# State-space stage: rows of B and C split in PSUM with minus identity, three C products on GpSimd

**Profile.** The page is one execution under the profiler, slowest core; times in us unless marked ns, Lnnn a source line. Parts: engine busy times, 40 slices in busy tenths (PEclk is TensorE's granted clock), DMA queues, the critical chain, the costliest instruction groups (busy, mean ns, idle before and its releaser), DMA issues. The chain is left out here.

```text
span 5693.6 us, 82351 instructions
## 1 busy us (share of the span) xinstructions
PE 4820.1 (85%) x24074; PEld 2653.9 (47%) x24074; DVE 4222.1 (74%) x6579; ACT 3083.2 (54%) x5281; POOL 3258.8 (57%) x2347
## 2 busy tenths in 40 slices
PE   5898888988888778997878899975997799985996
PEld 1333333333333343444434555543886355543885
DVE  5999999999999386034856788866885566666885
ACT  5666666666666355334545678752331577752331
POOL 3989889898898254213624444436333555646343
PEclk8999999999999999999989999987998899997997
DMA  2233433332222000200001333302564343312665
GB/s 84 90 114 124 133 126 125 130 108 87 86 89 80 7 0 0 90 0 0 0 7 26 98 96 91 90 19 83 187 192 157 83 97 98 97 30 81 190 195 177
DMA packets 209609, 508.04 MB, mean 89 GB/s; under 512 B 32592, under 2 KB 57552, under 8 KB 197840
## 3 DMA queue, kind: packets, MB, share of 16 engines
q1 hardware_dynamic: 190096, 464.92, 26.4%
q0 software_dynamic: 18176, 37.79, 1.8%
q10 hardware_dynamic: 960, 0.79, 0.1%
HBM read 381.73 MB, written 121.63 MB: 88 GB/s over the span
## 5 line engine op out<-in xcount | busy, mean ns | idle before, releaser
L396 POOL TENSOR_TENSOR mamba_bu<-mamba_du,mamba_b_all 128x1024 f32<-128x1024 f32 x512 | 1198.3, 2357 | 180.2 <-PE psum L490 164.5
L667 DVE TENSOR_TENSOR_SCAN mamba_bu<-psum,mamba_bu 128x512 f32<-128x512 f32 x1024 | 1188.8, 1204 | 66.9 <-POOL mamba_bu L396 32.8
L490 PE MATMUL psum<-mamba_bu,consts 128*128 128x512 f32 x2048 | 961.2, 592 | 0.0
L599 ACT ACTIVATE psum<-mamba_delta,A 128x510 f32<-128x510 f32 x1024 | 682.7, 683 | 383.5 <-DVE mamba_bu L667 370.2
L1982 POOL DMA_INDIRECT results<-ffn_moe_y_rows,ffn_moe_row_of x312 | 302.1, 968 | 484.6 <-DVE ffn_moe_y_rows L2139 404.0
L490 PEld LDWEIGHTS psum<-mamba_bu,consts 128*128 128x128 f32 x2048 | 391.4, 191 | 343.6 <-issue 325.4
L2074 ACT ACTIVATE ffn_moe_act<-ffn_moe_act 128x512 f32<-128x512 f32 x344 | 216.8, 630 | 610.3 <-DVE ffn_moe_act L2103 610.3
L673 DVE TENSOR_TENSOR mamba_bu<-mamba_bu,psum 128x1024 f32<-128x1024 f32 x448 | 535.9, 1196 | 2.7 <-PE psum L475 0.5
L2538 POOL TENSOR_TENSOR loc_q_bd<-loc_q_max,weights_l1a 128x512 fp32r<-128x512 f32 x256 | 274.9, 1102 | 356.6 <-DVE loc_q_max L2794 348.7
L2538 POOL TENSOR_TENSOR cau_q_bd<-cau_q_max,weights_l1b 128x512 fp32r<-128x512 f32 x256 | 258.2, 1040 | 237.0 <-DVE cau_q_max L2794 165.1
L2785 DVE TENSOR_REDUCE cau_top<-psum 128x2 f32<-128x512 f32 (+1 forms) x384 | 258.5, 691 | 178.9 <-PE psum L2608 161.9
(11 more groups left out here) (444 smaller groups left out, 11258.9 us busy)
## 6 DMA issues: line engine op xcount, KB each, us to landing
mamba_b_all<-b_rows SPq DMA_DIRECT2D x256, 512.0 KB, 4.4
ffn_moe_w_gu<-gate_up_parts SPq DMA_DIRECT2D x78, 1024.0 KB, 5.2
pairs<-empty_rows SPq DMA_DIRECT2D x16, 2112.0 KB, 9.8
ffn_moe_got<-pairs SPq DMA_DIRECT2D x78, 264.0 KB, 3.0
ffn_moe_w_down<-in_l_moe SPq DMA_DIRECT2D x78, 256.0 KB, 2.7
mamba_c_rows<-b_rows SPq DMA_DIRECT2D x32, 512.0 KB
qk_rows<-loc_qk SPq DMA_DIRECT2D x16, 1024.0 KB, 7.2
ffn_moe_back<-results SPq DMA_DIRECT2D x32, 512.0 KB, 4.7
```

What stands on the lines that cost most here:

```text
L396: nc.gpsimd.tensor_tensor(bu[:, J % BU, :, :], du[:, q % 2, :, :], b, ALU.mult).then_inc(bu_ready, 1)
L490: last = nc.tensor.matmul(ysum[:, h, :], mem.ident, bu[:, J % BU, h, :], start=False, stop=(n == NST - 1), skip_group_check=True)
L599: nc.scalar.activation(by_seq(dA[i % DECAYS])[:, :, 1:S], by_seq(delta[:, q % 2, h, :])[:, :, 1:S], ACT.Exp, scale=mem.A[:, q % 2, h * NST ...
L667: nc.vector.tensor_tensor_scan(bu[:, J % BU, h, :], dA[i % DECAYS], bu[:, J % BU, h, :], 0.0, ALU.mult, ALU.add).then_inc(scanned, 1)
```

**Old kernel.**

| what | value |
|---|---|
| median of three runs | 5706.63 us |
| the profiled execution's own time | 5695.56 us |
| its span in the profile | 5693.6 us |
| TensorE busy over the span | 85% |
| VectorE busy | 74% |
| ScalarE busy | 54% |
| GpSimd busy | 57% |
| state-space window, 260 to 1840 us: VectorE busy | 1532.93 of 1580 us |
| same window: GpSimd, TensorE, ScalarE busy | 1408.30, 1394.05, 1025.49 us |
| same window: products with B on GpSimd | 463, mean 2357 ns, so some 28.9 units |
| same window: the two subtractions on GpSimd | 29 each, means 1154 and 1162 ns |

**Reference program.**

```python
xz = x @ in_w.T
xc, z = jnp.split(xz, 2, axis=-1)
xct = lax.conv_general_dilated(xct, conv_w, (1,), [(D_CONV - 1, 0)], ..., feature_group_count=D_INNER) + conv_b[None, :, None]
xc = jax.nn.silu(jnp.transpose(xct, (0, 2, 1)))
x_dbl = xc @ xp_w.T
dt = x_dbl[..., :DT_RANK]
Bm = x_dbl[..., DT_RANK:DT_RANK + D_STATE]
Cm = x_dbl[..., DT_RANK + D_STATE:]
delta = jax.nn.softplus(dt @ dtp_w.T + dtp_b)
A = -jnp.exp(A_log)

def step(h, inp):
    u_t, d_t, B_t, C_t = inp
    dA = jnp.exp(d_t[..., None] * A)
    h = dA * h + (d_t * u_t)[..., None] * B_t[:, None, :]
    y = jnp.sum(h * C_t[:, None, :], axis=-1)
    return (h, y)
y = jnp.transpose(ys, (1, 0, 2)) + xc * Dskip
y = y * jax.nn.silu(z)
return y @ out_w.T
```

**Patch.** The rows of B and C are split in the PSUM bank in which x_dbl was made: TensorE adds minus identity times `first`, then minus identity times `second`, and ScalarE copies what is left to `parts`. The two subtractions on GpSimd go. The products with C on GpSimd are those of states 1, 6 and 11 instead of 2 and 7. The uses of the two work banks follow a fixed table, with one order in which they are made and another in which they are read. On TensorE and ScalarE the pieces of the next unit stand at other states. The tile `rest` goes and `minus16` is new; before the first unit ScalarE's pieces follow the same new order.

```diff
             nc.vector.tensor_scalar(mem.A[:, :, :], mem.A[:, :, :], -1.0, None, ALU.mult)
+            nc.vector.tensor_scalar(mem.minus16[:, :], mem.ident16, -1.0, None, ALU.mult)
...
-    POOLED_C = (2, 7)
+    POOLED_C = (1, 6, 11)
...
-        def front(q):
+        def made(q):
             return [("conv", q, 0), ("conv", q, 1), ("xdbl", q, 0), ("out", q - 2, 0), ("dt", q, 0), ("dt", q, 1), ("gate", q, 0), ("gate", q, 1)]
 
-        order = [use for q in range(UNITS + 2) for use in front(q) if 0 <= use[1] < UNITS]
-        position = {use: i for i, use in enumerate(order)}
+        def taken(q):
+            return [("conv", q, 0), ("conv", q, 1), ("out", q - 2, 0), ("dt", q, 0), ("xdbl", q, 0), ("dt", q, 1), ("gate", q, 0), ("gate", q, 1)]
+
+        BANK_OF = {("conv", 0): 0, ("conv", 1): 1, ("xdbl", 0): 0, ("out", 0): 1, ("dt", 0): 1, ("dt", 1): 0, ("gate", 0): 0, ("gate", 1): 1}
+
+        def counted(of):
+            return {use: i for i, use in enumerate(use for q in range(UNITS + 2) for use in of(q) if 0 <= use[1] < UNITS)}
+
+        position, position_read = counted(made), counted(taken)
+        last_in, before = {}, {}
+        for use in position:
+            bank_of_use = BANK_OF[use[0], use[2]]
+            before[use] = position_read[last_in[bank_of_use]] + 1 if bank_of_use in last_in else 0
+            last_in[bank_of_use] = use
+
+        def bank_for(use):
+
+            return work[BANK_OF[use[0], use[2]]]
...
-            def split_rest(q):
-                pool.wait_ge(first_ready, q + 1 + LEAD)
-                pool.sem_inc(PASSED[0], 1)
-                pool.wait_ge(work_read, position["xdbl", q, 0] + 1 + LEAD)
-                pool.sem_inc(PASSED[0], 1)
-                nc.gpsimd.tensor_tensor(rest[:, :], xdbl[:, :], first[:, :], ALU.subtract).then_inc(rest_ready, 1)
...
-            def split_last(q):
-                pool.wait_ge(second_ready, q + 1 + LEAD)
-                pool.sem_inc(PASSED[0], 1)
-                pool.wait_ge(rest_ready, q + 1 + LEAD)
-                pool.sem_inc(PASSED[0], 1)
-                pool.wait_ge(c_ready, C_UNIT * (q - 1) + LEAD)
-                pool.sem_inc(PASSED[0], 1)
-                nc.gpsimd.tensor_tensor(parts[:, q % 2, :], rest[:, :], second[:, :], ALU.subtract).then_inc(parts_ready, 1)
...
                     drive(q, n)
-                    if n == 11 and more:
-                        split_rest(q + 1)
-                    if n == 14 and more:
-                        split_last(q + 1)
                     if J >= LATE and by_pool(J - LATE):
                         weigh(J - LATE)
...
-                pe.wait_ge(work_read, position[use] - 1 + LEAD)
-                return work[position[use] % 2]
+                pe.wait_ge(work_read, before[use] + LEAD)
+                return bank_for(use)
...
+            def lessen(q, taken_part, ready):
+                pe.wait_ge(xdbl_read, q + 1 + LEAD)
+                pe.wait_ge(ready, q + 1 + LEAD)
+                nc.tensor.matmul(bank_for(("xdbl", q, 0)), mem.minus16[:, :], taken_part[:, :], start=False, stop=True,
+                                 skip_group_check=True).then_inc(lessened, 1)
+
             def project_dt(q, h):
                 to = claim(("dt", q, h))
-                pe.wait_ge(work_read, position["xdbl", q, 0] + 1 + LEAD)
+                pe.wait_ge(xdbl_read, q + 1 + LEAD)
                 nc.tensor.matmul(to, w["dtp_" + DIRS[q % 2]][0:RANK, h * 128:(h + 1) * 128], xdbl[0:RANK, :],
                                  start=True, stop=True).then_inc(work_ready, 1)
...
                     if n == 6 and q >= 1:
                         out(q - 1)
                     if more:
-                        if n in (7, 8):
-                            project_dt(q + 1, n - 7)
-                        if n in (11, 12):
-                            project_gate(q + 1, n - 11)
+                        if n == 7:
+                            lessen(q + 1, first, first_ready)
+                        if n == 8:
+                            project_dt(q + 1, 0)
+                            lessen(q + 1, second, second_ready)
+                        if n == 10:
+                            project_dt(q + 1, 1)
+                        if n in (12, 13):
+                            project_gate(q + 1, n - 12)
...
             def take_xdbl(q):
                 src = take(("xdbl", q, 0))
-                act.wait_ge(parts_ready, q + LEAD)
+                act.wait_ge(lessened, 2 * q + LEAD)
                 act.wait_ge(bc_stored, 16 * q + LEAD)
                 nc.scalar.activation(first[:, :], src, ACT.Identity, scale=w["from_64"]).then_inc(first_ready, 1)
-                nc.scalar.activation(xdbl[:, :], src, ACT.Identity).then_inc(work_read, 1)
+                nc.scalar.activation(xdbl[:, :], src, ACT.Identity).then_inc(xdbl_read, 1)
 
             def round_rest(q):
-                act.wait_ge(rest_ready, q + 1 + LEAD)
-                nc.scalar.activation(second[:, :], rest[:, :], ACT.Identity, scale=w["from_96"]).then_inc(second_ready, 1)
+                act.wait_ge(lessened, 2 * q + 1 + LEAD)
+                nc.scalar.activation(second[:, :], bank_for(("xdbl", q, 0)), ACT.Identity, scale=w["from_96"]).then_inc(second_ready, 1)
+
+            def take_parts(q):
+                act.wait_ge(lessened, 2 * q + 2 + LEAD)
+                act.wait_ge(c_ready, C_UNIT * (q - 1) + LEAD)
+                act.sem_inc(PASSED[0], 1)
+                nc.scalar.activation(parts[:, q % 2, :], bank_for(("xdbl", q, 0)), ACT.Identity).then_inc(parts_ready, 1)
+                act.wait_ge(parts_ready, q + 1 + LEAD)
+                act.sem_inc(work_read, 1)
...
-                    if n == 10 and q >= 1:
+                    if more and n == 8:
+                        take_xdbl(q + 1)
+                    if n == 9 and q >= 1:
                         out(q - 1)
                     if more:
                         if n == 9:
-                            take_xdbl(q + 1)
-                        if n in (10, 11):
-                            take_pre(q + 1, n - 10)
+                            round_rest(q + 1)
                         if n == 10:
-                            round_rest(q + 1)
+                            take_pre(q + 1, 0)
                         if n == 11:
+                            take_parts(q + 1)
+                            take_pre(q + 1, 1)
+                        if n == 12:
                             softplus_abs(q + 1)
-                        if n == 12:
                             softplus_exp(q + 1)
```

More of the change, by code:

```diff
@@ L274, in mamba @@
         parts = sb("parts", [2, T], BF16)
-        rest = sb("rest", [T])
         b_all = sb("b_all", [SLOTS, CHUNK, T])
@@ L281, in mamba @@
         ysum = mem.psum[:, 6:8, :]
-        (xpad_ready, work_ready, work_read, u_ready, z_ready, first_ready, rest_ready, second_ready, parts_ready, c_ready, soft_step, soft_ready, delta_ready, du_ready, bu_ready, dA_ready, scanned,
+        (xpad_ready, work_ready, work_read, u_ready, z_ready, xdbl_read, first_ready, lessened, second_ready, parts_ready, c_ready, soft_step, soft_ready, delta_ready, du_ready, bu_ready, dA_ready, scanned,
          weighed_vector, weighed_pool, summed, y_ready, zeroed, bc_stored) = ctx.enter_context(signals(
-            nc, "mamba", "xpad", "work", "work_read", "u", "z", "first", "rest", "second", "parts", "c_bc", "soft_step", "soft", "delta", "du", "bu", "dA", "scanned",
+            nc, "mamba", "xpad", "work", "work_read", "u", "z", "xdbl_read", "first", "lessened", "second", "parts", "c_bc", "soft_step", "soft", "delta", "du", "bu", "dA", "scanned",
             "weighed_vector", "weighed_pool", "summed", "y", "zeroed", "bc_stored"))
@@ L331, in _ @@
             for q in range(UNITS):
-                sp.wait_ge(work_read, position["xdbl", q, 0] + 1 + LEAD)
+                sp.wait_ge(xdbl_read, q + 1 + LEAD)
                 sp.dma_start(b_rows[q % 2], xdbl[32:32 + 2 * NST, :]).then_inc(bc_stored, 16)
@@ L335, in _ @@
                 sp.wait_ge(weighed_pool, len(POOLED_C) * (q - 1) + LEAD)
-                chosen = b_rows[q % 2, NST + POOLED_C[0]:NST + POOLED_C[1] + 1:POOLED_C[1] - POOLED_C[0], :]
+                chosen = b_rows[q % 2, NST + POOLED_C[0]:NST + POOLED_C[-1] + 1:POOLED_C[1] - POOLED_C[0], :]
                 sp.dma_start(c_rows[:, q % 2, :, :], chosen.unsqueeze(0).to_broadcast([D, len(POOLED_C), T])).then_inc(c_landed[q % 2], 16)
@@ L405, in weigh @@
                 nc.gpsimd.tensor_tensor(bu[:, J % BU, :, :], bu[:, J % BU, :, :], c, ALU.mult).then_inc(weighed_pool, 1)
-            split_rest(0)
-            split_last(0)
             step_size(0)
@@ L439, in convolve @@
                     claim(("conv", q, h))
-                to = by_seq(work[position["conv", q, h] % 2])
+                to = by_seq(bank_for(("conv", q, h)))
                 for k in (2 * half, 2 * half + 1):
@@ L504, in _ @@
             project_u(0)
```

(12 more changed lines are left out.)

**After the run.** New time over old: 1.0088, so slower.

The changed kernel takes 5755.66 us, the median of four runs (5751.70 to 5757.72), against 5707.08 us for the kernel before on the same chip: a ratio of 1.0088, 95% interval 1.0076 to 1.0100, or 48.6 us more. The profiled executions took 5753.71 and 5695.56 us.

A forecast was written before the change was run, and what follows sets the result against it. VectorE was taken to set the pace of the state-space stage. Per unit -1.1 (removed product) + 1.3 (late product) + 1.1 (Abs and Exp) = +1.3 us, times 31 units about +41 us: 5747 us, range 5712 to 5775.

The forecast's parts named there:

- The late product: TensorE makes the second step-size product after state 10's sums; ScalarE waits, delaying scan 12: 1.3 us of new VectorE idleness.
- The forecast's chain: State 9's product ends 920.94 us, then spread, four sums, second step-size product (924.06), ScalarE's copy, state 12's decay near 925.5.
- Abs and Exp between the decays of states 12 and 13: On ScalarE, 1.04 us each; scan 13 directly follows scan 12, and its decay comes 1.1 us late per unit.
- The removed product: One product with C per unit leaves VectorE: 1.11 us by start to start, alone saving about 36 us.
- Ln and Relu just fit: On ScalarE, the Ln and Relu behind Abs and Exp just fit under scan 13 and its product; no time added.
- The sum: Per unit -1.1 + 1.3 + 1.1 = +1.3 us, times 31 units about +41 us.
- GpSimd stays below VectorE: GpSimd swaps two 1.16 us subtractions for a 2.36 us product: about 49.5 of some 54.6 us per unit.
- The optimistic case: TensorE runs ahead, second step-size product ready before ScalarE asks; only removed product and part of Abs/Exp wait count: about 5675 us.

**Why the prediction was right, and which of its terms missed.**

The change moved one product with C per unit from VectorE to GpSimd and split the rows of B and C with TensorE products and ScalarE copies. The forecast was slower, 5747 us, and the kernel took 5755.66 us, inside the forecast range of 5712 to 5775.

The main cause: the new plan puts ScalarE, which works in order and makes the decays that VectorE's scans consume, before a TensorE product that is not made yet. The second step-size product is made behind the sums of state 10, and ScalarE asks for it ahead of the decays of state 12, so scan 12 starts 1.26 us late in every unit. From that copy on ScalarE works without a pause to the Relu that completes the next unit's step size. GpSimd waits 1.42 us for it, and VectorE waits at the head of the next unit for what GpSimd makes of it. This chain sets the ordinary unit, 56.35 us against 54.75 before. Two runs bear it out. With Abs left out, one operation of 1.05 us on the chain, the unit fell to 55.26 us and the time to 1.0025 of before. With the third product taken back from GpSimd and the new plan kept, no link is shorter, and the unit stayed at 56.3 us and the time at 1.0093 of before (the whole change: 1.0088). So the plan alone holds the loss, and while this chain is the longest the third product neither adds to it nor takes from it.

- The late product was forecast at 1.3 us per unit and measured 1.26. The forecast's chain, from the end of the product of state 9 over the sums and the late product to the copy and the decay, was right in each link.
- Abs and Exp between the decays of states 12 and 13 were forecast at 1.1 us and measured 0.91. The forecast has them as a wait of VectorE. That wait alone does not cost: with the third product back on VectorE it was gone and the unit as long. Abs and Exp cost because Ln, Relu and the step size stand behind them.
- The removed product was put at 1.11 us. VectorE's busy time fell by 0.94 us per unit.
- "Ln and Relu just fit" was off: GpSimd waited 1.42 us for the Relu, and VectorE then 0.4 to 0.7 us for GpSimd at the head of the next unit. The sum had nothing for this, which is most of the distance between the +1.3 us forecast per unit and the +1.60 us of the ordinary unit.
- "GpSimd stays below VectorE" was read from an average, put at 49.5 us per unit (the rows of before give 48.8, and it measured 48.96), and is the step that was unsound. At the end of a unit GpSimd has six operations of 2.36 us in a row, from the sums that free its tile to the first input of the next unit. In the kernel before, a subtraction of 1.16 us stood where the third product now stands, so the run is 1.2 us longer. With the late product moved ahead of the spread of state 10, both new ScalarE waits went, 1.7 us of waiting for GpSimd came in their place, and no unit was shorter than 55.3 us.
- The optimistic case, 5675 us should the product be ready in time, was therefore no real case. With the product in time at the end of state 9 the kernel took 1.0075 of the time before, and with Abs left out as well 1.0068. With the product made between the spread and the sums of state 10 it took 1.0209. What sets a unit is the slowest of three chains (VectorE's own work, ScalarE's up to the Relu, GpSimd's run at the end) and not a sum of waits.
- TensorE's clock was not counted. In the changed kernel the granted clock averages 0.97 in the state-space window, where it was 1.00, and two units of it took 58.33 us instead of 56.34. With the product moved to the end of state 9, half of the units lose 1.7 us to it.

How much would be left if the Relu came in time can be estimated from the changed kernel's rows: 56.35 less GpSimd's wait of 1.42 is 54.93 us, 0.2 us above the kernel before. The 55.33 us measured with the product moved to the end of state 9 lie 0.4 us above that, and there the sums of state 10 started some 0.47 us later. No run had the product in time with the sums undelayed, and none had it in time with only two products with C on GpSimd, so whether the split in PSUM can gain anything stays open.

Per unit the measured account is -0.94 us busy and +2.55 us idle, of which 1.26, 0.91 and 0.4 are the three waits; 30 units of +1.74 us on average give 52.3 us. The first `delta` starts 3.9 us later too, the second another 2.5 us, and a last stretch gives 0.5 back: +58.2 us between the two profiles, while the medians differ by 48.6 us. The profile of the kernel before was of a run 11.5 us under its median; where in the program those 11.5 us lie was not looked into.

While the copy waited 3.89 us for its product, ScalarE made no decay, though a bank for the first decay of state 12 had been free since the end of scan 10 (946.50); both decays followed at once when the wait was over, 1.26 us too late for scan 12. The trace agrees here with the Trainium skill (PSUM — Partial Sum Buffer, "Engine vs sequencer instructions"), by which the queues of ScalarE, VectorE and GpSimd are strict FIFO and matmuls complete in program order.

**What to carry to other kernels.**

When work of the next iteration is laced into the lists of in-order engines, put each consumer behind the latest moment at which its producer can be done, and check what stands behind it in the list: a waiting copy holds up the decays that the bottleneck needs. Follow that chain to the start of the next iteration: here it ran on through the step size to the first scan. Read an engine's slack from its longest run of work with no wait and not from its busy share; GpSimd, busy 87% of the window, had none at the end of a unit once ScalarE was in time. And before taking work off the bottleneck, ask which two of its instructions now stand side by side, and whether their inputs come that fast; here such a wait of 0.91 us cost nothing only because a longer chain stood behind it.

**What the runs showed of the hardware.**

The granted clock of TensorE dropped to the lower of its two levels (1.2 of 2.4 GHz) after short waits, and not always after the same one. With the second step-size product moved to the end of state 9, 3.17 us of waiting left the clock at 1.00 in one unit and was followed by 0.76 and then 0.60 in the next, with about the same instructions; in the changed kernel 3.46 us of waiting was followed by four sums in 3.51 us instead of 1.88 in one unit, and in the next the sums took 1.88. These are the changed kernel's two places:

```profile
902.65 0.50 PE L475 MATMUL psum<-mamba_parts,consts 128*128 128x512 bf16 x1 [3.46 <-DVE mamba_bu L691]
...
902.94 3.51 PE L490 MATMUL psum<-mamba_bu,consts 128*128 128x512 f32 x4
```

```profile
958.99 0.39 PE L475 MATMUL psum<-mamba_parts,consts 128*128 128x512 bf16 x1 [3.46 <-DVE mamba_bu L691]
...
959.22 1.88 PE L490 MATMUL psum<-mamba_bu,consts 128*128 128x512 f32 x4
```

The Trainium skill (TensorE: Matmul & The Clock Gate, "What's actually happening") has the gate watch recent activity in a window that runs freely and is not tied to the kernel; that the same wait is followed by a drop in one unit and not in the next agrees with it. The first of the two drops cost nothing: its unit took 56.34 us like the others. A drop cost 1.7 to 2.0 us per unit where it met the convolution at the head of a unit, behind which the spread of C for VectorE stands (57.01 against 55.34 us, 58.33 against 56.34).
